# The small stage behind the slices: order of the products, tables, masks and bias

### What does this kernel compute?

```python
fx = x @ W_fx.T + b_fx
st = einsum(fx, sw) / (sw.sum(rows) + 1e-5)             # 64 x 512, sw: slice weights
zxbcdt = st @ in_w.T                                    # z: 512, x: 512, B, C: 64 each, dt: 16
dt = softplus(dt + dt_bias)
xBC = silu(conv3(xBC) + conv_b)
dA = exp(dt * -exp(A_log))
h[t] = h[t-1] * dA[t] + dt[t] * B[t] * x[t];  y[t] = h[t] @ C[t]   # forwards and backwards, 8 heads
y = shift(y_fw) + shift(y_bw) + x * (x @ fcD_w.T + D)
yg = y * silu(z)
yg = yg * rsqrt(mean(yg**2) + 1e-5) * norm_w
ot = yg @ hy_out_w.T                                    # 64 x 512
out = einsum(ot, sw) @ out_w.T + out_b                  # for all 8192 rows
```

### What was edited?

All of it lies in the small block, but for the bias, which is now loaded as 64 equal rows. The bias of the slices is multiplied by `slice_sum`'s sums and added by VectorE. The product with `in_wt` is cut up: step sizes, B and C, x, each with a signal, and the gate part behind the products of the running sums. B and C have their convolution before x. The gate's sigmoid product comes before the masks, which go onto the 64 x 64 matrix `cb` instead of the eight matrices of `decay`. Two activations into `warm` are added, so that the tables of the exponential and of the root are loaded there, and the exponential of `a_log` goes to the start. Four memsets go to the start of VectorE's list. Square and sum, and the last two multiplications, are one operation each. The last copy is shared by ScalarE and VectorE.

```diff
...
-        b_fx = sb("b_fx", [1, S])
+        b_fx = sb("b_fx", [L, S])
...
-            sum_row = w5("sum_row", [1, S])
+            warm, cb2 = w5("warm", [L, 2]), w5("cb2", [L, 2, L])
...
                 def _(pe):
+                    for h in range(H):
+                        mm = pe.matmul(bank[0][0:L, h:h + 1], slice_sum[:, h * G:(h + 1) * G], ones[:, 0:1], start=True, stop=True)
+                    mm.then_inc(hp, 1)
...
-                    for h in range(H):
-                        pe.matmul(bank[0][0:L, h:h + 1], slice_sum[:, h * G:(h + 1) * G], ones[:, 0:1], start=True, stop=True)
-                    pe.matmul(bank[1][0:1, :], ones[:, 0:1], slice_sum[:], start=True, stop=True).then_inc(hp, 1)
-
...
-                    pe.wait_ge(ha, 1)
...
-                            pe.matmul(bank[2][0:L, g], t1[:, b, g], wfx_t[:, b, g], start=b == 0, stop=False)
-                        mm = pe.matmul(bank[2][0:L, g], sum_row[0:1, g], b_fx[0:1, g], start=False, stop=True)
+                            mm = pe.matmul(bank[2][0:L, g], t1[:, b, g], wfx_t[:, b, g], start=b == 0, stop=b == 1)
...
-                    pe.wait_ge(hv, 3)
+                    pe.wait_ge(hv, NV_U)
...
-                        pe.matmul(bank[4][0:L, :], u_t[:, b, :], in_wt[:, b, 0:S], start=b == 0, stop=b == 3)
-                    for b in range(4):
-                        pe.matmul(bank[5][0:L, 0:2 * H], u_t[:, b, :], in_wt[:, b, DT0:IN], start=b == 0, stop=b == 3)
-                    for q in range(4):
-                        for b in range(4):
-                            pe.matmul(bank[6][:, q * L:(q + 1) * L], in_wt[:, b, X0 + q * P:X0 + (q + 1) * P], u_t[:, b, :],
-                                      start=b == 0, stop=b == 3)
+                        mm = pe.matmul(bank[5][0:L, 0:2 * H], u_t[:, b, :], in_wt[:, b, DT0:IN], start=b == 0, stop=b == 3)
+                    mm.then_inc(hp, 1)
...
+                    mm.then_inc(hp, 1)
+                    for q in range(4):
+                        for b in range(4):
+                            mm = pe.matmul(bank[6][:, q * L:(q + 1) * L], in_wt[:, b, X0 + q * P:X0 + (q + 1) * P], u_t[:, b, :],
+                                           start=b == 0, stop=b == 3)
...
                     pe.wait_ge(hv, NV_DA)
...
+                    for b in range(4):
+                        mm = pe.matmul(bank[4][0:L, :], u_t[:, b, :], in_wt[:, b, 0:S], start=b == 0, stop=b == 3)
+                    mm.then_inc(hp, 1)
...
                     pe.wait_ge(hv, NV_ACT)
...
                     pe.wait_ge(hv, NV_MIX)
+                    pe.wait_ge(ha, 10)
...
                 def _(act):
...
-                    act.wait_ge(hp, 1)
-                    step(nc.scalar.copy(sum_row[:], bank[1][0:1, :]))
+                    step(nc.scalar.activation(a_log[:], a_log[:], ACT.Exp))
...
-                    step(nc.scalar.activation(a_log[:], a_log[:], ACT.Exp))
...
                     step(nc.scalar.activation(dt_log[:], dt_one[:], ACT.Ln))
+                    step(nc.scalar.activation(warm[:, 0:1], a_log[:, 0:1], ACT.Exp, scale=-1.0))
+                    act.wait_ge(hv, NV_CONV_BC)
+                    step(nc.scalar.activation(tap_bc[:], conv_bc[:], ACT.Exp, scale=-1.0))
...
-                    nc.scalar.activation(tap_x[:], conv_x[:], ACT.Exp, scale=-1.0)
-                    step(nc.scalar.activation(tap_bc[:], conv_bc[:], ACT.Exp, scale=-1.0))
+                    step(nc.scalar.activation(tap_x[:], conv_x[:], ACT.Exp, scale=-1.0))
+                    act.wait_ge(hp, 8)
...
-                    act.wait_ge(hp, 6)
-                    step(nc.scalar.copy(x_row[:], bank[6][0:L, :]))
...
+                    act.wait_ge(hp, 9)
+                    step(nc.scalar.copy(x_row[:], bank[6][0:L, :]))
+                    step(nc.scalar.activation(warm[:, 1:2], rsum[:, 0:1], ACT.Sqrt))
...
-                    act.wait_ge(hp, 8)
+                    act.wait_ge(hp, 11)
...
-                    act.wait_ge(hp, 10)
-                    for q in range(2):
-                        step(nc.scalar.copy(z_out[:, 2 * q:2 * q + 2, :].rearrange("p a c -> p (a c)"), bank[1 + q][:]))
+                    act.wait_ge(hp, 13)
+                    step(nc.scalar.copy(z_out[:, 0:2, :].rearrange("p a c -> p (a c)"), bank[1][:]))
...
                 def _(dve):
...
+                    step(v.memset(pad_x[:], 0.0))
+                    step(v.memset(pad_bc[:], 0.0))
+                    step(v.memset(mix[:], 0.0))
+                    step(v.memset(pairs[:], 0.0))
...
+                    step(v.tensor_tensor(gain[:], rsum[:], bank[0][0:L, 0:H], ALU.mult))
+                    step(v.tensor_tensor(h3(sq[:]), h3(b_fx[:]), last(gain[:], G), ALU.mult))
...
-                    assert step.n == 3
-                    step(v.memset(pad_x[:], 0.0))
-                    step(v.memset(pad_bc[:], 0.0))
+                    step(v.tensor_tensor(u_sb[:], u_sb[:], sq[:], ALU.add))
+                    assert step.n == NV_U
...
-                    dve.wait_ge(ha, 4)
+                    dve.wait_ge(ha, 3)
...
-                    dve.wait_ge(ha, 5)
+                    dve.wait_ge(ha, 4)
...
-                    step(v.tensor_copy(pad_x[:, :, KC - 1:], b4(bank[6][:, 0:4 * L])))
-                    step(v.tensor_copy(pad_bc[:, :, KC - 1:], bank[7][0:NS, 0:2 * L].rearrange("p (b l) -> p b l", b=2)))
-                    for pad, cw, bias, conv, tap in ((pad_x, cw_x, cb_x, conv_x, tap_x), (pad_bc, cw_bc, cb_bc, conv_bc, tap_bc)):
+                    def convolve(pad, cw, bias, conv, tap):
...
-                    assert step.n == NV_CONV, step.n
-                    dve.wait_ge(ha, 6)
-                    for conv, tap, out in ((conv_x, tap_x, act_x), (conv_bc, tap_bc, act_bc)):
+
+                    def sigmoid_product(conv, tap, out):
...
+                    dve.wait_ge(hp, 5)
+                    step(v.tensor_copy(pad_bc[:, :, KC - 1:], bank[7][0:NS, 0:2 * L].rearrange("p (b l) -> p b l", b=2)))
+                    convolve(pad_bc, cw_bc, cb_bc, conv_bc, tap_bc)
+                    assert step.n == NV_CONV_BC, step.n
+                    dve.wait_ge(hp, 6)
+                    step(v.tensor_copy(pad_x[:, :, KC - 1:], b4(bank[6][:, 0:4 * L])))
+                    convolve(pad_x, cw_x, cb_x, conv_x, tap_x)
+                    assert step.n == NV_CONV, step.n
+                    dve.wait_ge(ha, 6)
+                    sigmoid_product(conv_bc, tap_bc, act_bc)
+                    dve.wait_ge(ha, 7)
+                    sigmoid_product(conv_x, tap_x, act_x)
...
-                    dve.wait_ge(hp, 5)
+                    dve.wait_ge(hp, 7)
...
+                    dve.wait_ge(ha, 8)
+                    step(v.tensor_scalar(gate[:], gate[:], 1.0, None, ALU.add))
+                    step(v.reciprocal(gate[:], gate[:]))
+                    step(v.tensor_tensor(gate[:], gate[:], bank[4][0:L, :], ALU.mult))
+                    dve.wait_ge(hp, 9)
+                    step(v.tensor_copy(cb[:], bank[3][0:L, 0:L]))
+                    step(v.tensor_tensor(cb2[:, 0, :], cb[:], upto[:], ALU.mult))
+                    step(v.tensor_tensor(cb2[:, 1, :], cb[:], onward[:], ALU.mult))
+                    step(v.tensor_tensor(gain[:], bank[7][0:L, 0:H], d_skip[:], ALU.add))
...
-                    dve.wait_ge(hp, 6)
-                    step(v.tensor_copy(cb[:], bank[3][0:L, 0:L]))
-                    for a, mask in ((0, upto), (1, onward)):
+                    for a in range(2):
...
-                        step(v.tensor_tensor(part, part, mid(mask[:], H, L), ALU.mult))
-                        step(v.tensor_tensor(part, part, mid(cb[:], H, L), ALU.mult))
+                        step(v.tensor_tensor(part, part, mid(cb2[:, a, :], H, L), ALU.mult))
...
-                    step(v.memset(mix[:], 0.0))
...
-                    step(v.tensor_tensor(gain[:], bank[7][0:L, 0:H], d_skip[:], ALU.add))
+                    dve.wait_ge(ha, 10)
...
-                    step(v.tensor_scalar(gate[:], gate[:], 1.0, None, ALU.add))
-                    step(v.reciprocal(gate[:], gate[:]))
-                    step(v.tensor_tensor(gate[:], gate[:], bank[4][0:L, :], ALU.mult))
-                    dve.wait_ge(hp, 7)
+                    dve.wait_ge(hp, 10)
...
-                    step(v.tensor_tensor(sq[:], y_sb[:], y_sb[:], ALU.mult))
-                    step(v.tensor_reduce(ms[:, 0:1], sq[:], AX.X, ALU.add))
+                    step(v.scalar_tensor_tensor(sq[:], y_sb[:], 1.0, y_sb[:], ALU.mult, ALU.mult, accum_out=ms[:, 0:1]))
...
-                    dve.wait_ge(ha, 10)
+                    dve.wait_ge(ha, 12)
...
-                    step(v.tensor_scalar(y_sb[:], y_sb[:], ms[:, 3:4], None, ALU.mult))
-                    step(v.tensor_tensor(y_sb[:], y_sb[:], norm_w[:], ALU.mult))
-                    step(v.memset(pairs[:], 0.0))
+                    step(v.scalar_tensor_tensor(y_sb[:], y_sb[:], ms[:, 3:4], norm_w[:], ALU.mult, ALU.mult))
...
```

(17 more changed lines are left out.)

### What did one profiled run look like?

The page is one execution under the profiler, slowest core; times in us unless marked ns, Lnnn a source line. Parts: engine busy times, 40 slices in busy tenths (PEclk is TensorE's granted clock), DMA queues, the critical chain, the costliest instruction groups (busy, mean ns, idle before and its releaser), DMA issues. The chain is left out here.

```text
span 1869.2 us, 24260 instructions
## 1 busy us (share of the span) xinstructions
PE 1627.7 (87%) x5844; PEld 1006.1 (54%) x5844; DVE 1467.1 (78%) x4230; ACT 1300.7 (70%) x1893; POOL 1122.0 (60%) x983
## 2 busy tenths in 40 slices
PE   7997799999999999999999999964888978873898
PEld 6784355555555555555555555542444534443777
DVE  5664799999999999999999999986799855416122
ACT  2336988889888889888898888903988876821000
POOL 2333777777787878877777777845246555200710
PEclk9998999999999999999999999976999998965999
DMA  7576999999899999899999989724343230410576
GB/s 188 186 254 247 351 341 336 341 355 351 333 344 342 351 354 344 336 346 343 356 343 342 335 342 356 272 64 139 110 178 100 78 98 35 147 52 0 143 202 189
DMA packets 150089, 463.78 MB, mean 248 GB/s; under 512 B 33530, under 2 KB 103439, under 8 KB 141526
## 3 DMA queue, kind: packets, MB, share of 16 engines
q1 hardware_dynamic: 105730, 369.34, 52.3%
q0 software_dynamic: 33792, 83.86, 15.0%
q10 hardware_dynamic: 10448, 9.26, 1.4%
HBM read 428.84 MB, written 51.65 MB: 257 GB/s over the span
## 5 line engine op out<-in xcount | busy, mean ns | idle before, releaser
L763 POOL DMA_INDIRECT near<-node_table,column x576 | 728.7, 1265 | 217.7 <-issue 158.4
L734 ACT ACTIVATE seen<-adj 128x5120 bf16<-128x5120 f32 (+1 forms) x128 | 462.0, 3609 | 2.0
L729 ACT ACTIVATE seen<-adj 128x8192 bf16<-128x8192 f32 x64 | 450.0, 7031 | 15.9 <-PEq L344 9.8
L656 PE MATMUL p_f<-adj,fold_diag 128*128 128x512 f32 x768 | 391.6, 619 | 9.8 <-PEq L344 9.6
L656 PE MATMUL p_f<-half,fold_diag 128*128 128x512 f32 x640 | 299.8, 600 | 0.0
L676 PE MATMUL p_o<-near,ident 128*128 128x256 f32 x1280 | 295.3, 387 | 3.1 <-DVE near L578 3.1
L676 PEld LDWEIGHTS p_o<-near,ident 128*128 128x128 f32 x1280 | 249.5, 195 | 64.9 <-issue 32.4
L1350 ACT ACTIVATE ex<-logit,top 128x64 f32<-128x64 f32 x528 | 175.7, 338 | 18.6 <-DVE top L1287 18.5
L578 DVE TENSOR_TENSOR near<-near,w 128x1280 f32<-128x1280 f32 x128 | 185.2, 1488 | 2.2
L656 PEld LDWEIGHTS p_f<-half,fold_diag 128*128 128x128 f32 x640 | 117.3, 191 | 123.6 <-issue 123.6
L811 DVE SCALAR_TENSOR_TENSOR half<-adj 128x2560 f32<-128x2560 f32 x64 | 181.0, 2828 | 0.0
(11 more groups left out here) (323 smaller groups left out, 2604.9 us busy)
## 6 DMA issues: line engine op xcount, KB each, us to landing
adj<-in_adj SPq DMA_DIRECT2D x64, 4096.0 KB
slice_weights_t<-sw_t SPq DMA_DIRECT2D x66, 256.0 KB, 2.0
big<-slice_weights_t SPq DMA_DIRECT2D x66, 256.0 KB, 3.0
near<-node_table,column POOLq DMA_INDIRECT x576
node_table<-row_out SPq DMA_DIRECT2D x64, 132.0 KB, 3.7
resid<-residual_rows SPq DMA_DIRECT2D x64, 132.0 KB, 3.3
near<-node_table SPq DMA_DIRECT2D x64, 132.0 KB, 14.2
x_rows<-resid SPq DMA_DIRECT2D x64, 128.0 KB, 2.6
```

What stands on the lines that cost most here:

```text
L656: mm = pe.matmul(p_f[u][:, side * SPAN:(side + 1) * SPAN], fold_diag[:, g * P:(g + 1) * P], src[:, block * SPAN:(block + 1) * SPAN], start ...
L729: nc.scalar.activation(seen[:], adj[:, u, :], ACT.Sign, accum_out=count[:, tile:tile + 1]).then_inc(counted, 1)
L734: nc.scalar.activation(seen[:, at], adj[:, tile % 2, at], ACT.Abs, accum_out=totals[:, part, tile:tile + 1]).then_inc(counted, 1)
L763: pool.indirect_dma_start(out=near[:, tile % NEARS * SLOTS + k, :], out_offset=None, in_=node_table, in_offset=bass.IndirectOffsetOnAxis(a ...
```

### What were the times without the change?

| | us |
|---|---|
| time, median of 3 runs | 1871.57 (1870.55 to 1872.79) |
| the profiled execution's own time | 1871.02 |
| its span | 1869.2 |
| TensorE busy over the span | 1627.7 (87%) |
| VectorE busy over the span | 1467.1 (78%) |

### Faster or slower?

The edit saved 1.2% of the run time.

The changed kernel takes 1850.43 us (median of 4 runs, 1847.81 to 1851.34), the kernel before 1872.18 us (4 runs, 1870.55 to 1873.65). The ratio is 0.9883 (95% interval 0.9863 to 0.9903): 21.7 us, or 1.2%, faster. The forecast was 1849 us, with a range of 1845 to 1853.5.

The account below looks back on a forecast made before the run. The prediction took the small block's serial chain, which the last loop waits for, to set the time: what leaves the chain leaves the time. Its terms summed to about -22.9 us, giving 1849 us, range 1845 to 1853.5.

Parts of the forecast that it names:

- Start of the block: Before the product with in_wt: row sums, their copy and eight bias products go, one VectorE addition comes; about -5.1 us.
- Step sizes first: In the product with in_wt: step sizes wait for eight small matmuls, not 11.4 us; 0.7 comes back for x; about -9.8.
- The clock: TensorE's clock, 0.50 until about 1679 us, was taken to rise after close work, also for the x and gate products.
- the exception: If the clock does not rise, x and gate products take about 7 us each, some 4 us are lost: 1853 us.
- The gate's sigmoid product moved: The 4.5 us product stops hiding the mixing product and hides decay's 2.0 us exponential and the transposes instead; -0.8 us.
- Exponential's table: ScalarE's exponential, with a table load in it, no longer holds VectorE for 2.09 us; -2.0 us.
- Root's table, square and sum, scale and weight, memset of `pairs`: Two pairs of operations joined; the memset of pairs and the root's 1.28 us table load leave the chain; -3.2 us.
- Masks: On the small matrix: two passes of 0.72 us and a memset of 0.6 go, about 0.65 comes; -1.4 us.
- Last copy: At the end of the stage, one of two copies runs beside the other; -0.6 us.
- The way to a slower kernel: Last loop starts and stays at the low clock for over a hundred matmuls, about 1873 us; chance of slower 0.01.

### Why was the prediction right, and where its steps missed?

**The cause.** The last loop starts when the small block ends, so what is cut out of the block's chain shows in the time. The block went from 79.22 to 57.70 us, 21.5 us, and the time fell by 21.7 us. Three parts share this about equally, as shown by putting them back one after another. With the old order of the product with `in_wt` back, the block took 64.10 us (the order: 6.4 us) and the kernel 1861.8 us beside 1876.3 us for the kernel before: 14.5 us faster, with a block 15.1 us shorter. With the bias of the slices back on TensorE too, it took 71.57 us (the bias: 7.5 us) and the kernel 1867.4 us: 8.9 us faster, with a block 7.7 us shorter. What is left of the change is worth the other 7.7 us: in that trace 3.1 for the norm (joined operations, the root's table, a memset), 2.05 for the exponential of B and C in an earlier place, 1.4 for the masks on the small matrix, 0.7 for the gate's place, and small rests. The new order alone, in the kernel before, cut the block to 71.26 us (8.0 us) and the time by 5.6 us. Each block length is that of one traced execution, and two of the changed kernel differ by 1.0 us, so a share is known to about 1 us.

**The forecast** was a chain shorter by 22.9 us, 1849 us, and 97 in 100 for faster. The direction and the size were right. Three terms were off and partly cancelled: the start of the block gave 1.7 us more than forecast, the wait for x and the late gate part together cost 2.8 us more. So it is in part luck that the sum came so close.

- *Start of the block, -5.1 forecast, -6.8 measured.* The forecast took out the row of sums, its copy and the eight one-row bias products, and put in one VectorE addition. It priced each bias product at its own rows, 0.4 us. But the slice products took 8.2 us with them and 3.65 without, at a clock of 0.50 both times: 0.57 us for each. The transposes behind them also ran faster, 0.46 instead of 0.68 us, as the clock had just risen.
- *Step sizes first, -9.8 forecast, -8.3 measured.* The 16 columns of the step sizes now stand first in the product with `in_wt`. The wait for them fell by 10.63 us, as forecast (11.4 to 0.75). The new wait of VectorE for the x product was put at 0.7 us and was 2.36, since the x product took 7.09 us at a clock of 0.50, where it had taken 3.79 at full clock.
- *The clock.* This step failed: the forecast took the rise in the kernel before as the result of close work, let the clock rise for the x product too, and made the low clock the exception, at 1853 us. TensorE worked from 1668 to 1687 us without a break and the clock stood at 0.50 from 1669 to 1686. The exception came, and cost less than the 4 us put on it: 1.7 more for x, and 1.24 for the gate's exponential, 2.9 in all. With four products of no use in TensorE's waits the clock held at 1.00 until the gate part was done, both waits vanished, and the block took 55.63 us, in one execution. The Trainium skill, "TensorE: Matmul & The Clock Gate", section "What's actually happening", says that the chip's look at TensorE's activity runs free of the kernel, so that the point of the change shifts; the traces agree: behind the slice products two executions of the changed kernel had 0.95 and 0.50, and blocks of 57.70 and 58.73 us.
- *The gate's sigmoid product moved, -0.8 forecast, +0.45 measured.* The two stretches that it left and entered changed by -3.36 and +3.81 us. The forecast counted the late exponential of the gate only in its exception; less that wait of 1.24 us the sum is -0.8. With the old order back, where the gate part is early, the two stretches changed by -3.36 and +2.61 us, -0.75 in all.
- *Exponential's table, -2.0 forecast.* The forecast took away VectorE's wait of 2.09 us for the exponentials, with a table load in it, and that wait is gone. But the early load is not what removed it: with the early loads taken out, VectorE still did not wait for these exponentials. Nor is it the order of TensorE's products: with the new order alone the wait stood at 2.09 us, and with the old order and its one signal back in the changed kernel it was absent. What the kernels without it share is that ScalarE takes the exponential of B and C before VectorE has convolved x, and that of x while VectorE works on B and C.
- *Root's table, square and sum, scale and weight, memset of `pairs`, -3.2 forecast, -3.09 measured*; the forecast took out two joined operations, a memset and the load; with the root's load put back, 1.28 us of it returned. The Trainium skill, "ScalarE: Activation LUTs", section "What ACT_TABLE_LOAD costs", puts the load at about 1283 ns and a drain of about 1380 ns beside it. The trace agrees with the first (1.28 us). It has nothing of the second: a load starts 0.01 us after the logarithm ends, and the next activation 0.01 us after the load.
- *Masks, -1.4 forecast, -1.39 measured. Last copy, -0.6 forecast, -0.33 measured*: VectorE's copy took 0.69 us, and ScalarE's began 0.27 us behind it.

The way to a slower kernel, a last loop at the low clock, did not come: its clock was 1.00.

### What carries over to other kernels?

In a block where small matrices pass from engine to engine, list the chain by starts of operations and cut it where one engine's queue puts a long product that is needed late ahead of a short one that is needed at once; then split the signal, or the short one still waits for the group. Price such a reordering by the whole wait less the new waits it makes, because everything behind it is due sooner too: here 10.6 us of wait were worth 6.4 to 8.0. A table load or a memset is worth moving only if nothing else would have covered it; look for the wait on the consuming engine, not at the load. Here the root's load was worth its 1.28 us, and the exponential's nothing, as its consumer had other work once B and C came before x.

### What did the runs show of the hardware that was not expected?

- The granted clock rose at about 1665.5 us in a wait, just as the slice products ended, fell at about 1669, and stood at 0.50 through 17 us of work without a break. In a second execution of the same kernel it did not rise at that point. A price for TensorE work between waits has to carry both levels: 3.79 and 7.09 us for the same 32 records.
- A product of one row by 64 columns between products of 128 rows cost 0.57 us of the chain for each head, at the low clock. Its own records account for 0.40 of it, from their start to the next start; the rest is that the full products of a head took 0.62 us with it and 0.46 without.
- The last loop, with the same instructions, took 128.3 and 132.4 us in two traces of the changed kernel, and 130.4 us in that of the kernel before. Whole executions of the changed kernel spread from 1844.7 to 1851.8 us. Differences of a few microseconds between single executions say nothing here; the length of the small block is steadier, within 1.0 us in two traces.
